# A fused attention and MLP block: the second MLP batch prepared in spare PSUM columns over three batches, and two first stores of fc1 sums ahead of two weight loads

**Profile.** How to read it: one execution, slowest core, us unless ns; L and a number is a source line. 1 busy time by engine, 2 the same in 40 slices (tenths; PEclk the granted TensorE clock), 3 DMA queues, 4 the chain that set the end, 5 groups by cost and what they waited for, 6 DMA issues and landing times.

```text
span 1722.1 us, 35575 instructions
## 1 busy us (share of the span) xinstructions
PE 1686.9 (98%) x11672; PEld 1539.0 (89%) x11672; DVE 1140.4 (66%) x2724; ACT 958.2 (56%) x2165; POOL 505.9 (29%) x740
## 2 busy tenths in 40 slices
PE   6999999999999999999999999999999999999998
PEld 3699999999999999988998888888888999999998
DVE  4788888888888888887732434432346766766676
ACT  4677777777777777776754444443434333333332
POOL 1355555655556555555001121112000000000000
PEclk8999999999999999999999999999999999999999
DMA  9511111110111111112646766767356676666665
GB/s 253 152 42 42 41 55 55 55 55 27 55 55 55 55 35 47 56 60 69 208 144 235 243 228 231 244 229 239 137 194 206 209 224 203 207 218 206 201 218 179
DMA packets 111443, 244.04 MB, mean 142 GB/s; under 512 B 12160, under 2 KB 27276, under 8 KB 111376
## 3 DMA queue, kind: packets, MB, share of 16 engines
q1 hardware_dynamic: 111376, 243.17, 44.0%
HBM read 157.97 MB, written 85.16 MB: 141 GB/s over the span
## 4 chain that ended last, share of the span: by engine, by line
PE 93%; DMA 2%; DVE 1%; ACT 1%; SPq 1%; issue 1%; DVEq 0%; ACTq 0%
PE acc L1567 27%; PE acc L1780 22%; PE q_ps L661 20%; PE y_ps L722 7%; PE pt_ps L691 3%; PE ts_ps L681 3%; PE ts_ps L673 2%; PE tk_ps L673 2%; PE o_ps L697 1%; PE y_ps L599 1%; PE y_ps L641 1%; DMA ada<-ada_b_dram 1%; PE y_ps L709 1%; PE acc L1718 1%; PE o_ps L699 1%
## 5 line engine op out<-in xcount | busy, mean ns | idle before, releaser
L1303 POOL TENSOR_TENSOR rpow<-ssg,minus_half 128x8 f32<-128x8 f32 x128 | 222.1, 1735 | 322.5 <-DVE ssg L1200 322.5
L1780 PE MATMUL acc<-w_hi,a_hi 128*128 128x288 f32 x987 | 293.4, 297 | 4.0 <-DVE a_lo L1916 3.8
L1780 PE MATMUL acc<-w_lo,a_hi 128*128 128x288 f32 x987 | 290.4, 294 | 0.0
L1780 PE MATMUL acc<-w_hi,a_lo 128*128 128x288 f32 x987 | 290.1, 294 | 0.0
L1832 ACT ACTIVATE a_hi<-a_lo_raw 128x896 fp32r<-128x896 f32 x144 | 137.1, 952 | 217.0 <-PE acc L1780 216.2
L1589 ACT ACTIVATE g<-acc,fc_b 128x512 f32<-128x512 f32 (+1 forms) x162 | 102.0, 639 | 236.5 <-PE acc L1567 230.6
L897 ACT ACTIVATE pr<-ts_ps,neg_max 128x128 f32<-128x128 f32 x512 | 145.9, 368 | 97.3 <-DVE neg_max L1151 97.0
L1780 PEld LDWEIGHTS acc<-w_hi,a_hi 128*128 128x128 f32 x987 | 185.5, 188 | 7.6 <-issue 4.4
L1780 PEld LDWEIGHTS acc<-w_lo,a_hi 128*128 128x128 f32 x987 | 185.8, 188 | 0.0
L1780 PEld LDWEIGHTS acc<-w_hi,a_lo 128*128 128x128 f32 x987 | 185.7, 188 | 0.0
L1599 DVE TENSOR_TENSOR g<-g 128x256 f32<-128x256 f32 (+1 forms) x81 | 31.9, 394 | 223.2 <-ACT g L1589 223.2
(11 more groups left out here) (202 smaller groups left out, 3852.8 us busy)
## 6 DMA issues: line engine op xcount, KB each, us to landing
a_lo_raw<-gelu_sums SPq DMA_DIRECT2D x144, 384.0 KB, 3.3
gelu_sums<-g SPq DMA_DIRECT2D x63, 768.0 KB, 4.0
xin<-x_dram SPq DMA_DIRECT2D x32, 288.0 KB, 2.9
xres<-x_dram SPq DMA_DIRECT2D x32, 288.0 KB, 3.2
gate<-gate_msa_rows SPq DMA_DIRECT2D x32, 288.0 KB, 4.0
x_after_attention<-x SPq DMA_DIRECT2D x32, 288.0 KB, 2.1
row<-x_after_attention SPq DMA_DIRECT2D x32, 288.0 KB, 4.3
bias<-gated_fc_bias_rows SPq DMA_DIRECT2D x32, 288.0 KB, 4.7
```

Source lines behind the costliest of these rows:

```text
L1303: nc.gpsimd.tensor_tensor(rpow[:, :], ssg[:, :], minus_half[:, :], ALU.pow).then_inc(qk_pow, 1)
L1780: ins = nc.tensor.matmul(acc[:, bank, 0:NH], a[:, s, :], w[:, s, :], start=(k == 0 and j == 0), stop=(k == MP - 1 and j == 2))
```

**Old kernel.**

| | before |
|---|---|
| median of three runs | 1718.3 us |
| the profiled execution, its own time | 1723.9 us |
| its span | 1722.1 us |
| TensorE matmul busy | 1686.9 us, 98% |
| VectorE busy | 1140.4 us, 66% |
| ScalarE busy | 958.2 us, 56% |
| GpSimd busy | 505.9 us, 29% |
| mean granted TensorE clock | 0.993 |
| TensorE on the chain that ended last | 93% of the span |

**Computes.**

```python
def rmsnorm(x, g, d):
    n = jnp.linalg.norm(x, axis=-1, keepdims=True)
    return x / jnp.maximum(n, EPS) * d ** 0.5 * g
def modulate(x, scale, shift):
    return x * (1.0 + scale[:, None, :]) + shift[:, None, :]
B, N, D = x.shape                       # 32, 128, 576
mod = silu(c) @ ada_w.T + ada_b
shift_msa, scale_msa, gate_msa, shift_mlp, scale_mlp, gate_mlp = jnp.split(mod, 6, axis=-1)
gate_msa, gate_mlp = jnp.tanh(gate_msa), jnp.tanh(gate_mlp)
h = modulate(rmsnorm(x, g1, D), scale_msa, shift_msa)
qkv = (h @ qkv_w.T + qkv_b).reshape(B, N, 3, HEADS, HEAD_DIM).transpose(2, 0, 3, 1, 4)
q, k, v = qkv[0], qkv[1], qkv[2]        # 16 heads of 36
q = rmsnorm(q, qg, HEAD_DIM) * HEAD_DIM ** (-0.5)
k = rmsnorm(k, kg, HEAD_DIM)
attn = softmax(einsum('bhqd,bhkd->bhqk', q, k))
o = einsum('bhqk,bhkd->bhqd', attn, v).transpose(0, 2, 1, 3).reshape(B, N, D)
x = x + gate_msa[:, None, :] * (o @ proj_w.T + proj_b)
h2 = modulate(rmsnorm(x, g2, D), scale_mlp, shift_mlp)
m = gelu(h2 @ fc1_w.T + fc1_b, approximate=True) @ fc2_w.T + fc2_b    # hidden 2304
x = x + gate_mlp[:, None, :] * m
```

**Change tried.** Batch 1 of the MLP is no longer prepared in one piece in the last slot of the last batch. Its rows are loaded two batches earlier, its norm is made in batch B-3, and its five transposed blocks are put, two, two and one, into columns 384 to 511 of the two banks of `y_ps` in the last three batches, each together with the transposes of the next batch's own input; ScalarE and VectorE modulate them there into a scratch tile, and one copy and one subtraction split that. The output's transposes wait for those blocks in place of the fourth and fifth sets of `h`. The stores of fc1's sums of pairs 0 and 1 are issued ahead of the loads of weight pairs 7 and 8 (before, that of pair 0 stood behind pair 7's load and that of pair 1 behind pair 8's). Declarations of the two semaphores are left out of the diff.

```diff
--- before.py
+++ after.py
@@ -454,6 +457,13 @@
         HI_AT = {(B - 4, 1): (0, 0), (B - 4, 2): (0, 1), (B - 3, 1): (1, 0), (B - 3, 2): (1, 1)}
         LO_AT = {(B - 4, 3): (0, 0), (B - 3, 0): (0, 1), (B - 3, 1): (0, 2),
                  (B - 3, 3): (1, 0), (B - 2, 0): (1, 1), (B - 2, 1): (1, 2)}
+
+        SECOND_AT = {B - 3: (0, 3), B - 2: (1, 4), B - 1: (2,)}
+        SECOND_MADE = {B - 3: 2, B - 2: 4, B - 1: 5}
+
+        def second_block(k):
+
+            return y_ps[:, 0 if k < ACT_BLOCKS else 1, 3 * P:4 * P]
 
         def late(b):
             return b if isinstance(b, int) and b >= B - 4 else None
@@ -543,9 +553,10 @@
                         mlp.load_w1(sp, n)
                 if isinstance(b, int) and b == B - 2:
                     sp.wait_ge(x_scaled, b + 2)
+                    sp.dma_start(xin[:, :], x1_d[0]).then_inc(x_in, 16)
+                if isinstance(b, int) and b == B - 4:
                     sp.wait_ge(x1_out, 32)
                     sp.dma_start(x_rows[:, 0:D], x1_d[1]).then_inc(second_in, 16)
-                    sp.dma_start(xin[:, :], x1_d[0]).then_inc(x_in, 16)
                 if early == 2:
                     x1_out_of(b - 2)
 
@@ -579,11 +590,11 @@
             mlp.load_x(sp, 3)
             x1_out_of(B - 2)
             load_rows(B - 1)
-            for n in (6, 7):
+            mlp.load_w1(sp, 6)
+            mlp.store_g(sp, 0, 0)
+            mlp.store_g(sp, 0, 1)
+            for n in (7, 8):
                 mlp.load_w1(sp, n)
-            mlp.store_g(sp, 0, 0)
-            mlp.load_w1(sp, 8)
-            mlp.store_g(sp, 0, 1)
             x1_out_of(B - 1)
             mlp.sync(sp)
 
@@ -617,13 +628,12 @@
             coef_part(0)
             coef_part(1)
 
-            def second_transposed():
+            def second_transposed(blocks):
 
                 pe.wait_ge(second_scaled, 2)
-                pe.wait_ge(h_made, (B + 1) * KT)
-                for k in range(KT):
-                    last = nc.tensor.transpose(x_block(k), x_normed[:, k * P:(k + 1) * P], ident[:, :])
-                last.then_inc(x_t, 1)
+                for k in blocks:
+                    nc.tensor.transpose(second_block(k), x_normed[:, k * P:(k + 1) * P], ident[:, :]
+                                        ).then_inc(second_t, 1)
 
             def x_transposed(b):
                 pe.wait_ge(x_scaled, b + 1)
@@ -637,6 +647,8 @@
                     pe.wait_ge(coef_made, 4)
                 else:
                     pe.wait_ge(gated_done, b - 2)
+                if late(b - 1) in SECOND_AT:
+                    second_transposed(SECOND_AT[late(b - 1)])
                 for k in range(KT):
                     last = nc.tensor.transpose(x_block(k), xn[:, k * P:(k + 1) * P], ident[:, :])
                 last.then_inc(x_t, 1)
@@ -704,7 +716,9 @@
                 pe.wait_ge(o_dup, b + 1)
                 if not isinstance(b, int) or b >= 1:
                     pe.wait_ge(gated_done, b)
-                pe.wait_ge(h_made, (B + 2 if isinstance(b, int) and b >= B - 2 else b + 3) * KT)
+                pe.wait_ge(h_made, (B + 1 if isinstance(b, int) and b >= B - 2 else b + 3) * KT)
+                if late(b + 1) in SECOND_AT:
+                    pe.wait_ge(second_made, SECOND_MADE[late(b + 1)])
                 for k in range(KT):
                     last = nc.tensor.transpose(y_flat[:, k * P:(k + 1) * P], o[:, k * P:(k + 1) * P], ident[:, :])
                 last.then_inc(o_t, 1)
@@ -749,8 +763,6 @@
                     qkv(g, parity, BEFORE_SCORES[g], 9)
                     if g == 0:
                         pe.wait_ge(h_split, b + 1)
-                    if g == 3 and isinstance(b, int) and b == B - 1:
-                        second_transposed()
                     qkv(g, parity, 9, 14)
                 if three:
                     pe.wait_ge(probs_split, u - 2)
@@ -863,6 +875,18 @@
                 nc.scalar.activation(x_scratch[:, 0:D], x_rows[:, 0:D], ACT.Square, accum_out=x_ss[:, :]
                                      ).then_inc(second_squared, 1)
 
+            def modulate_second(k):
+                if k == 0:
+                    act.wait_ge(coef_made, 4)
+                nc.scalar.activation(x_scratch[:, k * P:(k + 1) * P], second_block(k), ACT.Identity,
+                                     bias=coef[:, 2, k, 1:2], scale=coef[:, 3, k, 1:2]).then_inc(second_made, 1)
+
+            def second_hi():
+                act.wait_ge(second_made, KT)
+                act.wait_ge(h_hi_made, B + 1)
+                nc.scalar.activation(h2_hi[:, :, 1, :], x_scratch[:, :].rearrange("p (k t) -> p k t", t=T), ACT.Copy
+                                     ).then_inc(h_hi_made, 1)
+
             def modulate(b, k):
 
 
@@ -933,11 +957,7 @@
                     w_hi(5)
                     bias_hi(1)
                 if g == 3 and isinstance(b, int) and b == B - 1:
-                    act.wait_ge(x_t, B + 2)
-                    act.wait_ge(h_split, B + 1)
-                    for k in range(ACT_BLOCKS):
-                        modulate(B + 1, k)
-                    h_hi_of(B + 1, 1)
+                    second_hi()
                 if two and g in PROBS_FIRST:
                     probs_hi_of(u, early > 0 or g >= 3)
                 if one:
@@ -956,13 +976,16 @@
                     tanh_of(2 + g, g)
                 if run and (late(b), g) in HI_AT:
                     tile_hi(*HI_AT[(late(b), g)])
-                if (late(b), g) == (B - 2, 3):
+                if (late(b), g) == (B - 4, 3):
                     square_second()
                 if g == 2 and run:
                     act.wait_ge(x_t, b + 2)
                     act.wait_ge(h_split, b + 1)
                     for k in range(ACT_BLOCKS):
                         modulate(b + 1, k)
+                    for k in SECOND_AT.get(late(b), ()):
+                        if k < ACT_BLOCKS:
+                            modulate_second(k)
                     h_hi_of(b + 1, 1 - parity)
                 if g == 3 and early >= 1:
                     ot_hi_of(b - 1)
@@ -1062,6 +1085,15 @@
                 nc.vector.tensor_scalar(x_normed[:, D:DX], x_rows[:, KF * P:D], x_r[:, 1:2], None, ALU.mult
                                         ).then_inc(second_scaled, 1)
 
+            def modulate_second(k):
+                nc.vector.tensor_scalar(x_scratch[:, k * P:(k + 1) * P], second_block(k), coef[:, 3, k, 1:2],
+                                        coef[:, 2, k, 1:2], ALU.mult, ALU.add).then_inc(second_made, 1)
+
+            def second_lo():
+                dve.wait_ge(h_hi_made, B + 2)
+                nc.vector.tensor_tensor(h2_lo[:, :, 1, :], x_scratch[:, :].rearrange("p (k t) -> p k t", t=T),
+                                        h2_hi[:, :, 1, :].bitcast(F32), ALU.subtract).then_inc(h_split, 1)
+
             def scale_x(b):
                 dve.wait_ge(x_rnorm, b + 1)
                 if not isinstance(b, int) or b >= 1:
@@ -1139,10 +1171,8 @@
                     dve.wait_ge(probs_hi, u - 2)
                     nc.vector.scalar_tensor_tensor(out=pt_lo[:, :], in0=pt_ps[:, :], scalar=P_SCALE, in1=pt_hi[:, :],
                                                    op0=ALU.mult, op1=ALU.subtract).then_inc(probs_split, 1)
-                if g == 3 and isinstance(b, int) and b == B - 1:
-                    h_lo_of(B, 0)
                 if g == 0 and not run:
-                    h_lo_of(B + 1, 1)
+                    second_lo()
                 if two:
 
                     dve.wait_ge(scores_done, u - 1)
@@ -1186,8 +1216,6 @@
                         dve.wait_ge(qk_pow, u)
                     nc.vector.tensor_reduce(ss[:, :], sq[:, :].rearrange("p (a c) -> p a c", c=HD), AX_X, ALU.add
                                             ).then_inc(qk_summed, 1)
-                if g == 3 and isinstance(b, int) and b == B - 1:
-                    modulate(B + 1)
                 if three:
                     dve.wait_ge(o_summed, u - 2)
                     if gg == 0 and not (isinstance(b, int) and b == 0):
@@ -1202,7 +1230,7 @@
                     if gg == 3:
                         dve.wait_ge(o_normed, u - 2)
                         nc.vector.tensor_copy(o[:, D:DX], o[:, KF * P:D]).then_inc(o_dup, 1)
-                if g == 3 and not (isinstance(b, int) and b == B - 1):
+                if g == 3:
                     h_lo_of(b + 1, 1 - parity)
                 if run:
                     dve.wait_ge(v_first, u + 1)
@@ -1212,11 +1240,14 @@
                                             v_part(g, 0), ALU.subtract).then_inc(v_left, 1)
                 if g == 2 and run:
                     modulate(b + 1)
+                    for k in SECOND_AT.get(late(b), ()):
+                        if k >= ACT_BLOCKS:
+                            modulate_second(k)
                 if g == 1 and run:
                     scale_x(b + 1)
-                if (late(b), g) == (B - 1, 0):
+                if (late(b), g) == (B - 3, 0):
```

(17 more changed lines are left out.)

**Estimate beforehand.** TensorE, busy 98% of the span, was taken as the bound. Two waits and two half-speed stretches made 10.8 us; 10.8 - 1.3 - 0.5 - 0.7 = 8.3 us gained, 1710.0 us, 1706.5 to 1715.0 in 8 cases of 10.

**Outcome.** About level: a run takes 0.18% less time than it did.

The changed kernel takes 1717.41 us, the median of 20 runs (1714.22 to 1721.62), against 1720.01 us for the kernel before, also over 20 runs (1718.05 to 1724.78). The ratio is 0.9982 with a 95% interval of 0.9974 to 0.9990. By the ratio that is a gain of about 3.1 us (1.7 to 4.5; the two medians differ by 2.6 us), real but less than half of the 8.3 us forecast.

A forecast was written before the change was run, and what follows sets the result against it.

The forecast's parts named there:

- TensorE bounds the kernel and its work stays the same: Whole kernel: TensorE is busy 98% of the span, so only its idle time and slow stretches can be won.
- The wait of 3.5 us at attention's end: Output's transposes wait for PSUM columns holding the second MLP batch; the wait goes, except about 1.3 us for its low part.
- Behind that wait 2.8 us are lost to the clock: After attention's end, until about 816 us: some 5.8 us of work at clock 0.50, about 2.8 us lost.
- Moving the stores ahead of the weight loads: In fc1: the 2.8 us wait for a GELU goes nearly whole, 0.7 us kept; 1.7 us of clock also counted.
- The 1.7 us of clock behind that second wait: Around fc1's GELU wait: mean clock 0.83 over ten microseconds, 3.4 us at half speed, 1.7 us lost.
- The sum: Two waits and two slow stretches, together 10.8 us; less 1.3, 0.5 and 0.7 leaves 8.3 us gained.
- The preparation in earlier slots costs 0.5 us of new waits: Modulation moved into earlier slots gives VectorE under a microsecond more in a slot; 0.5 us allowed for new waits.
- The way to a slower kernel: Last batches: spare-column blocks and VectorE's late subtraction each hold TensorE some 3 us, the clock falls again, 1721 us.

**Why the prediction was wrong.**

The main cause of the outcome: the new order of the two stores, forecast to give 3.8 of the 8.3 us, gave nothing, and the kernel gained 3.1 us. With that order alone in the kernel before, the ratio was 1.0005 (0.9993 to 1.0017); with the preparation alone it was 0.9983 (0.9970 to 0.9995), as much as the 0.9982 of the whole change. The whole gain comes from the preparation of the second batch, which was forecast to give 4.5 us.

**TensorE bounds the kernel and its work stays the same.** Right: 98% busy before and after, and where the change acts the time came from idle time and clock.

**The wait of 3.5 us at attention's end goes, but some 1.3 us stay for the second batch's low part.** Right in size. After the change TensorE waits 0.3 us for that batch's high part and 0.85 us for its low part, 1.2 us together, at a clock that stays at 1.00. Idle time there fell by 2.3 us.

**Behind that wait 2.8 us are lost to the clock.** The size was wrong in two ways. First, work of 5.9 us at a granted clock of 0.50 is not 2.9 us lost. In the first trace of before it took 5.9 us from the output's transposes to the scores behind the first fc1 tile; after the change the same work took 5.17 us, of which 1.2 us were waits, so 4.0 us at full clock, and 1.9 us were lost. Second, not each execution loses that: in a second trace of the kernel before, the same wait of 3.5 us left only 3 us of work at half clock, and the stretch took 5.0 us, 1.0 us more than at full clock. With the stores' order alone changed it was 5.7 us at half clock and a stretch of 5.9 us again. From the transposes near 725 us to those scores the first trace of before took 89.3 us, the second 88.3 us, and the changed kernel 85.1 us: a gain of 4.2 or 3.2 us, for which the forecast, its allowance for new waits included, had 4.5 us.

The Trainium skill, in "TensorE: Matmul & The Clock Gate", Part 1, says that the window in which the chip watches TensorE's activity runs freely and does not begin with the kernel, so that one kernel shows different amounts of slow work at its start from run to run. The traces here agree for slow work behind a wait: one wait of 3.5 us, then 5.9, 3 and 5.7 us of work at 1.2 GHz.

**Moving the stores ahead of the weight loads gives back the 2.8 us wait for a GELU nearly whole, and 1.7 us of clock with it.** This is the step that failed: it took the wait for one GELU as the only limit and overlooked a second one on the same chain, which was already in place. Times here are counted from the scores that follow the first fc1 tile. The first half of the step came true. The store of pair 0, issued at 18.9 us in place of 19.3, landed after 4.1 us in place of 6.4, and the GELU of pair 2 started at 23.0 us in place of 25.8. But the sync engine does not issue the store of pair 2 before the last store of rows after attention has landed. That one took 5.0 us to land before and 4.9 us after, where the median of the 32 such stores is 2.1 us, and in both kernels the store of pair 2 went out as it landed. Its issue even came 0.9 us later, at 24.9 us in place of 24.0, as it now stood in the queue right behind the moved loads of pairs 7 and 8. The store of pair 2 went out at 29.8 us in place of 29.0, 3.3 us behind its sums in place of 1.5. The GELU of pair 4, which needs that store, started at 32.2 us in place of 32.4: before, ScalarE came to it without idle time from its late start on pair 2, and now it sat idle for 2.6 us. The norm of batch 3 came late behind it in ScalarE's queue. In fc1's first block TensorE then waited 3.3 us in four pieces for GELUs and normed inputs, against 2.8 us in one piece before and 3.8 us in three pieces in a second trace of the kernel before.

With only that wait of the sync engine moved behind the store of pair 2, the GELU of pair 4 started at 30.1 us, TensorE's idle time between 840 and 850 us fell from 2.84 to 0.94 us and the rest of fc1's first block from 46.1 to 44.0 us. With the wait moved but the stores in their old order the GELU of pair 4 started at 32.2 us and the same stretch took 46.1 us. So the first two stores were a true limit, with a second just behind it. This rests on one trace of each kernel: the ratios to before, 0.9975 (0.9962 to 0.9987) and 0.9977 (0.9961 to 0.9993), do not tell the two apart, nor either from the 0.9982 of the whole change.

In "DMA: Bandwidth & Descriptors", section "Queues, rings and completion order", the Trainium skill says that each DMA engine takes the descriptors of a ring in their order and that a transfer's semaphore increment lands only after that engine's earlier writes. The traces agree in so far as the last store of rows, which follows weight loads in the queue, landed after 4.0 to 5.3 us in all seven of them in place of 2.1, and the store of pair 0 after 6.4 us behind the load of pair 7 and after 4.1 us ahead of it.

The 1.7 us of clock behind that second wait were no gain to be had. The stretch took 46.4 us in the trace where the clock fell to 0.83 over ten microseconds and 46.2 us in the one where it stayed at 1.00: in the latter TensorE waited 1.0 us more: 3.2 us for GELUs and 0.6 us for a normed input, against 2.8 us for a GELU. So it seems that TensorE was ahead of ScalarE's chain in this stretch, and half speed used up time in which it would have waited.

**The sum was set against the wrong base.** The 10.8 us came from one profiled execution, of 1723.9 us, and were taken off a median of 1718.3 us, that of three runs; over 20 runs the kernel before took 1720.0 us. Of the 6.2 us between the two profiled spans 1.5 us lie ahead of the transposes near 725 us, where the two kernels do the same work but for one load. Over seven traces that point was reached between 721.8 and 726.8 us.

**The preparation in earlier slots costs 0.5 us of new waits.** Right: the trace shows one, of 0.4 us, in the first of the three batches, where the output's transposes wait for ScalarE to read a block in the spare columns.

**The way to a slower kernel** (new waits of 3 us with a falling clock) did not come: the two waits it names were 0.4 and 0.85 us, the longest new wait anywhere was 1.25 us, for the normed input of batch 3, and the clock held.

**What to carry to other kernels.**

When a wait is removed from an in-order queue, look for the next limit on the same chain before counting the gain: list what the same queue waits for next, at what time that wait ends whatever is moved, and what the moved transfer now pushes back. Read a gain stretch by stretch between landmarks that both traces have, as a start that varies by 5 us hides one of 3 us, and do not count clock loss in a stretch in which another engine's chain is the slower one. A clock loss seen in one trace is one draw: take the idle time as sure and the clock as a range.

**What the runs showed of the hardware.**

- One and the same wait of 3.5 us left TensorE at a granted clock of 0.50 until 5.9 us of work had passed in one execution, 3 us in another and 5.7 us in a third (that one with the stores' order changed); a wait of about 2.7 us was followed by a slow stretch in one trace of the kernel before (0.83 over ten microseconds) and by none in the other.
- Work at half the clock took less than twice as long: 5.9 us for what took 4.0 us at full clock, in a mix of transposes of 128 columns and matmuls of 256 columns in which each has a weight load of its own.
- A store of rows of 288 KB, 2.1 us from issue to landing as the median of 32, took 4.0 to 5.3 us in the seven traces where it followed weight loads in the same queue.
- The first 50 us, in which the DMA share was 1.07 between 20 and 30 us, vary most from execution to execution: in those ten microseconds TensorE was busy for 2.4 to 4.4 us in the seven traces. The first store of rows was issued between 116.6 and 121.8 us, and from there to the point near 725 us each trace took 604.9 to 605.2 us.
